# A convolution stage's norm coefficients: Newton steps on VectorE, or a power on GpSimd

**Profile.** How to read it: one execution, slowest core, us unless ns; L and a number is a source line. 1 busy time by engine, 2 the same in 40 slices (tenths; PEclk the granted TensorE clock), 3 DMA queues, 4 the chain that set the end, 5 groups by cost and what they waited for, 6 DMA issues and landing times. The chain is left out here.

```text
span 2820.2 us, 37107 instructions
## 1 busy us (share of the span) xinstructions
PE 2715.9 (96%) x13162; PEld 2245.7 (80%) x13162; DVE 1799.1 (64%) x3201; ACT 988.2 (35%) x2030; POOL 108.0 (4%) x65
## 2 busy tenths in 40 slices
PE   7997999999999999999999999999999988899999
PEld 5665788888788888887888888788888876688888
DVE  4888765666766666677666666676666665862221
ACT  3555333333333333333333333333333333442121
POOL 2110000000000000000000000000000000221110
PEclk9998999999999999999999999999999998999999
DMA  5320322222122222222222222222222214000000
GB/s 128 75 60 32 105 75 82 74 97 97 53 96 84 81 75 82 75 82 71 80 75 97 96 83 82 68 83 75 82 79 77 84 58 158 1 23 23 30 23 31
DMA packets 55465, 206.65 MB, mean 73 GB/s; under 512 B 6784, under 2 KB 7168, under 8 KB 53312
## 3 DMA queue, kind: packets, MB, share of 16 engines
q1 hardware_dynamic: 54976, 204.74, 22.4%
q10 hardware_dynamic: 384, 0.52, 0.1%
HBM read 196.85 MB, written 8.39 MB: 73 GB/s over the span
## 5 line engine op out<-in xcount | busy, mean ns | idle before, releaser
L837 PE MATMUL at_proj<-qr_xhi,at_whi 128*128 128x512 f32 x1536 | 617.2, 402 | 9.2 <-DVE qr_xlo L247 5.8
L839 PE MATMUL at_proj<-qr_xhi,at_wlo 128*128 128x512 f32 x1536 | 602.3, 392 | 0.0
L838 PE MATMUL at_proj<-qr_xlo,at_whi 128*128 128x512 f32 x1536 | 601.0, 391 | 0.0
L996 ACT CAST at_ohi<-at_ov 128x512 fp32r<-128x512 f32 x128 | 75.0, 586 | 848.2 <-PE at_ov L1240 848.2
L837 PEld LDWEIGHTS at_proj<-qr_xhi,at_whi 128*128 128x128 f32 x1536 | 290.2, 189 | 67.0 <-issue 4.8
L839 PEld LDWEIGHTS at_proj<-qr_xhi,at_wlo 128*128 128x128 f32 x1536 | 289.7, 189 | 63.8
L838 PEld LDWEIGHTS at_proj<-qr_xlo,at_whi 128*128 128x128 f32 x1536 | 290.8, 189 | 56.5
L1258 PE MATMUL at_out<-at_wohi,at_ohi 128*128 128x512 f32 x1008 | 311.6, 390 | 4.0 <-DVE at_wolo L1106 3.0
L1258 PE MATMUL at_out<-at_wohi,at_olo 128*128 128x512 f32 x1008 | 311.4, 390 | 0.0
L1258 PE MATMUL at_out<-at_wolo,at_ohi 128*128 128x512 f32 x1008 | 311.3, 390 | 0.0
L1113 DVE TENSOR_TENSOR h<-h,at_out 128x1024 f32 (+1 forms) x126 | 152.8, 1213 | 210.3 <-PE at_out L1258 210.3
(11 more groups left out here) (269 smaller groups left out, 3987.6 us busy)
## 6 DMA issues: line engine op xcount, KB each, us to landing
at_wstage<-in_w_qkv_dram SPq DMA_DIRECT2D x192, 512.0 KB, 3.6
at_ostage<-in_w_o_dram SPq DMA_DIRECT2D x128, 512.0 KB, 4.5
cv_x<-in_x_dram SPq DMA_DIRECT2D x32, 512.0 KB, 6.4
out_dram<-h SPq DMA_DIRECT2D x15, 512.0 KB, 2.7
fn_w_lo_raw<-in_w_t_dram SPq DMA_DIRECT2D x8, 512.0 KB, 8.6
fn_qka_lo_raw<-in_qka_t_dram SPq DMA_DIRECT2D x5, 512.0 KB, 12.5
fn_w_lo_raw<-in_dft_fwd_dram SPq DMA_DIRECT2D x4, 512.0 KB, 7.9
shared_raw<-in_a_route_dram SPq DMA_DIRECT2D x1, 544.0 KB, 3.6
```

Of the source, the lines that this page charges most:

```text
L837: pe.matmul(proj[:, j % 2, :], hi[:, w], x_hi[:, k, :], start=(k == 0), stop=False)
L838: pe.matmul(proj[:, j % 2, :], hi[:, w], x_lo[:, k, :], start=False, stop=False)
L839: last = pe.matmul(proj[:, j % 2, :], lo[:, w], x_hi[:, k, :], start=False, stop=(k == KT - 1))
```

**Old kernel.**

| what | value |
|---|---|
| time, median of 3 runs | 2813.33 us (2813.25 to 2821.99) |
| the profiled execution, its span | 2820.2 us |
| mean granted TensorE clock | 0.984 |
| TensorE (PE) busy | 2715.9 us, 96% |
| VectorE (DVE) busy | 1799.1 us, 64% |
| ScalarE (ACT) busy | 988.2 us, 35% |
| GpSimd (POOL) busy | 108.0 us, 4%, 65 instructions |

**Computes.**

```python
def groupnorm1(x, gamma, beta):
    m = jnp.mean(x, axis=(1, 2), keepdims=True)
    v = jnp.mean((x - m) ** 2, axis=(1, 2), keepdims=True)
    xn = (x - m) * jax.lax.rsqrt(v + EPS)
    return xn * gamma[None, :, None] + beta[None, :, None]
h = conv1d(x, conv_in_w, stride=1, pad=3)              # x: 16 x 64 x 2048, h: 128 channels
h = jax.nn.gelu(groupnorm1(h, gn1_w, gn1_b), approximate=False)
h = conv1d(h, dw_w, stride=2, pad=2, groups=H) + dw_b[None, :, None]
h = conv1d(h, pw_w)
h = jax.nn.gelu(groupnorm1(h, gn2_w, gn2_b), approximate=False)
...
h = h + attention(layernorm(h))                         # layernorm: (x - m) / sqrt(v + eps), by rows
```

**Modification.**

`var` stays on VectorE. The inverse root becomes one `tensor_tensor` with `pow` and an exponent tile of -0.5 on GpSimd, and scale, the product with the mean, and shift follow there. `coef` is now raised by GpSimd, and `middle` waits for it before it overwrites the mean. The four columns of the first quarter's row coefficients move to GpSimd whole.

```diff
+def root_of(pool, y, v, exponent):
+
+    return pool.tensor_tensor(y, v, exponent, ALU.pow)
...
-    def first_coefficients(self, dve):
-
-        link = Links(dve, self.norm, 1)
-        dve.wait_ge(self.moments, self.MOMENTS)
-        link(dve.tensor_scalar(self.var[:, :], self.around[:, :], 1.0 / L, EPS, ALU.mult, ALU.add))
-        rsqrt(dve, self.rstd[:, :], self.var[:, :], self.tmp[:, :], link)
-        dve.tensor_tensor(self.shift[:, :], self.minus[:, :], self.rstd[:, :], ALU.mult)\
-           .then_inc(self.norm, self.LINKS - link.n)
+    def first_coefficients(self, pool, exponent):
+
+        link = Links(pool, self.norm, 1)
+        pool.wait_ge(self.moments, self.MOMENTS)
+        link(pool.tensor_scalar(self.var[:, :], self.around[:, :], 1.0 / L, EPS, ALU.mult, ALU.add))
+        link(root_of(pool, self.rstd[:, :], self.var[:, :], exponent))
+        pool.tensor_tensor(self.shift[:, :], self.minus[:, :], self.rstd[:, :], ALU.mult)\
+            .then_inc(self.norm, self.LINKS - link.n)
...
+                def coefficients(it):
+
+                    link = Links(pool, root, (it - 1) * ROOT_LINKS + 1)
+                    gamma_beta = ch[:, 1:5].rearrange("p (n c) -> p n c", c=2)
+                    if early(it, 2):
+                        pool.wait_ge(root, 1)
+                        pool.wait_ge(rest_loaded, 48)
+                    pool.wait_ge(chain, it * CHAIN_LINKS)
+                    if not early(it, 4):
+                        pool.wait_ge(gelu2, it - 3 if not isinstance(it, int) else min(it - 3, NB))
+                    link(root_of(pool, rstd[:, :], var[:, :], exponent[:, 0:2]))
+                    link(pool.tensor_tensor(scale[:, :], gamma_beta[:, :, 0], rstd[:, :], ALU.mult))
+                    link(pool.tensor_tensor(tmp[:, :], mean[:, :], scale[:, :], ALU.mult))
+                    assert link.n == ROOT_LINKS
+                    pool.tensor_tensor(shift[:, :], gamma_beta[:, :, 1], tmp[:, :], ALU.subtract).then_inc(coef, 1)
...
                 def body(it, par, on):
                     if early(it, 1):
                         split_in(0, 0)
+                    if not early(it, 2):
+                        coefficients(it - 1)
                     if on(-1):
-
-                        if not early(it, 2):
-                            pool.wait_ge(coef, it - 1)
                         split_in(it + 1, 1 - par)
+                    if from_end(it) == 5:
+                        rows.first_coefficients(pool, exponent[:, :])
...
                     link = Links(dve, chain, (it - 1) * CHAIN_LINKS)
                     dve.wait_ge(mean_mm, 2 * it - 1)
+                    if not early(it, 2):
+                        dve.wait_ge(coef, it - 1)
                     dve.tensor_copy(mean[:, :], sp[:, 0:2])
...
                 def tail(it):
 
-                    link = Links(dve, chain, (it - 1) * CHAIN_LINKS + MIDDLE_LINKS)
-                    gamma_beta = ch[:, 1:5].rearrange("p (n c) -> p n c", c=2)
                     dve.wait_ge(mean_mm, 2 * it)
-                    if not early(it, 4):
-                        dve.wait_ge(gelu2, it - 3 if not isinstance(it, int) else min(it - 3, NB))
-                    link(dve.tensor_scalar(var[:, :], sp[:, 0:2], EPS, None, ALU.add))
-                    rsqrt(dve, rstd[:, :], var[:, :], tmp[:, :], link)
-                    link(dve.tensor_tensor(scale[:, :], gamma_beta[:, :, 0], rstd[:, :], ALU.mult))
-                    link(dve.tensor_tensor(tmp[:, :], mean[:, :], scale[:, :], ALU.mult))
-                    assert link.n == CHAIN_LINKS - MIDDLE_LINKS
-                    dve.tensor_tensor(shift[:, :], gamma_beta[:, :, 1], tmp[:, :], ALU.subtract).then_inc(coef, 1)
+                    dve.tensor_scalar(var[:, :], sp[:, 0:2], EPS, None, ALU.add).then_inc(chain, 1)
...
                     if on(1) or on(3):
                         middle(it)
-                    if from_end(it) == 5:
-                        rows.first_coefficients(dve)
                     if on(2):
                         taps(it - 2, par, (3, 4))
```

More of the change, by code:

```diff
@@ L279, in conv_stage @@
         dummy = sb("cv_dummy", [P, 1])
+        exponent = sb("cv_exponent", [P, QB])
         st = [sb(f"cv_st{n}", [P, 4, 6]) for n in range(2)]
@@ L295, in conv_stage @@
         head_done = [sem(f"cv_head_done{n}") for n in range(2)]
-        chain = sem("cv_chain")
+        chain, root = sem("cv_chain"), sem("cv_root")
         mean_mm = sem("cv_mean_mm")
@@ L303, in conv_stage @@
         MIDDLE_LINKS = 3
-        CHAIN_LINKS = MIDDLE_LINKS + 1 + RSQRT_LINKS + 2
+        CHAIN_LINKS = MIDDLE_LINKS + 1
+        ROOT_LINKS = 3
         DW_LINKS = DW - 1
@@ L366, in _ @@
                 pool.memset(g[:, :, GW - 1:GW], 0.0).then_inc(pads, 1)
+                pool.memset(exponent[:, :], -0.5).then_inc(root, 1)
                 constants(pool, ident, ones_mean, filled)
```

**Effect.** Run time went down by 0.57%.

| what | before | after |
|---|---|---|
| median | 2816.73 us (5 runs, 2813.25 to 2821.99) | 2802.37 us (5 runs, 2798.97 to 2803.58) |
| ratio, 95% interval | | 0.9943 [0.9932, 0.9953] |
| span of the profiled execution | 2820.2 us | 2797.9 us |
| TensorE busy, 60 to 180 us | 113.45 of 120 us | 118.29 of 120 us |
| VectorE busy, 60 to 180 us | 105.74 of 120 us | 91.48 of 120 us |

By the ratio the kernel is 16 us faster (13 to 19).

What follows compares the result with a forecast made beforehand. The prediction took the loop's cycle through var, shift, first tap and other taps as the bound, with TensorE capping the gain. 9 us from the loop plus 2 to 3 us from the rows gave 2802 us, range 2796 to 2828.

Steps and rivals of the forecast that it cites:

- Only the latency of the shift counts, not VectorE's freed time: Convolution's steady loop: VectorE is freed of some 2.7 us, but the first tap still waits for the shift.
- GpSimd needs some 2 us against 2.7 us, the power 0.5 to 1 us of them: Norm's small steps: power estimated from a 223 ns cast, three further steps with hand-over about 1 us.
- The step shortens by 0.7 us, until TensorE is full; 13 steps make 9 us: Convolution loop: shorter cycle, capped by TensorE's waits for GELU and deviations, 0.69 us an iteration; about 13 iterations.
- The first quarter's row coefficients give 2 to 3 us more: End of the stage: VectorE loses a chain as long as the loop's, of which 2 to 3 us count.
- A sum of 11 to 12 us: Whole kernel: 9 us from the loop plus 2 to 3 us from the first quarter's rows.
- 2802 us: Expected kernel time, range 2796 to 2828 us; chance 0.53 for faster by over 0.3%.
- A power of 3 us would make the kernel slower, near 2829 us: Loop's power on GpSimd: at 3 us, latency 4 us and each cycle 1.2 us longer; slower had chance 0.23.

**Why the prediction was right.**

The main cause is the shorter way from the variance to the shift (the last of the norm's coefficients, for which ScalarE waits): 2.91 us after var began before the change, 1.84 us after it. It gave 8.5 of the 14.4 us between the medians, in 13 steps of the loop that went from 13.85 to 13.19 us, at a granted clock of 1.00 in both kernels. Moving the norms alone gave the same steps and a ratio of 0.9957 [0.9943, 0.9971]. The other 6 us lie outside these steps, and their cause stays open.

- *Only the latency of the shift counts, not VectorE's freed time.* Right, for the loop. With the power computed four times the kernel was 21 us slower than before although VectorE was just as free; with 2.45 us of other work put on VectorE it kept the loop's gain, with VectorE busier than before.
- *GpSimd needs some 2 us against 2.7 us, the power 0.5 to 1 us of them.* Right, a little high: from the end of var to the end of the shift it took 1.68 us, the power 0.70 us.
- *The step shortens by 0.7 us, until TensorE is full; 13 steps make 9 us.* Right: 0.65 us a step, 8.5 us, though the shift came 1.07 us earlier. The matmuls' waits for the GELU of h and for the deviations are gone and TensorE is busy 118.29 us in 120. That it is now TensorE which sets the step is read from this share; no run shortened the shift further.
- *The first quarter's row coefficients give 2 to 3 us more.* Not shown either way. Moved alone they gave 0.5 us, between 3.4 us faster and 2.3 us slower; added to the norms they gave 1.6 us by the medians, with overlapping intervals. The prediction priced them by their length on VectorE. What it left out is that GpSimd computes them beside VectorE's taps: moved alone, the power of four columns took 1.95 us there, and ScalarE waited 0.85 us for the result, against 0.79 us before. In the changed kernel the power began 0.50 us before the taps, took 1.01 us, and ScalarE did not wait.
- *A sum of 11 to 12 us.* Too small: the medians differ by 14.4 us, the ratio says 13 to 19. The sum has nothing for what the norms' coefficients do in the four times that they are made behind the loop. With the norms moved alone, the end of the stage was 3.3 us shorter, but that is one trace against another, and executions of one kernel lie up to 11 us apart. Nor was it tried how much of the end is TensorE's granted clock. From 215 to 310 us it fell to its lower level, 1.2 GHz (0.50 in five-microsecond stretches), in both kernels, each time after stretches in which TensorE waited; from the last of the 13 steps to attention's first addition to h its mean was 0.88 before and 0.92 after, 0.92 with the rows alone and 0.89 with the norms alone. The clock over the whole run does not explain the gain: at the same mean of 0.986 the kernel before took 2816.16 to 2819.34 us in eight executions and the changed one 2802.37 and 2802.72 us in two.
- *2802 us.* The measured 2802.37 us is nearer than the sum deserves, by luck: the forecast was counted from 2813.33 us, the median of three executions, and five gave 2816.73 us. The base was 3.4 us too low and the gain 2 to 3 us too small. The range of 2796 to 2828 us left room for a slower kernel too.
- *A power of 3 us would make the kernel slower, near 2829 us.* Right in kind: with 3.02 us of power it took 2835.98 us. That is 21 us more than before, where 16 us had been forecast; the 13 steps took 16 us more than before, as forecast, and the end of the stage, left out again, some 3 us.

**What to carry to other kernels.**

When a chain of tiny instructions sits on a loop's cycle, count its latency and not the busy time that it takes off an engine: moving it to a slower, idle engine pays if that engine has the result earlier, and up to the point where the next engine is full. Look at what runs beside the chain in its new place: the same power of four columns took 1.01 us where VectorE's two-input taps began half way through it, and 1.95 us where they had begun before it. Do the same before adding filler work to test an engine's load, and test a part of a change inside the whole as well as alone: its neighbours may differ.

**What the runs showed of the hardware.**

A two-input VectorE instruction and a two-input GpSimd instruction can hold each other up. With small two-input steps (two columns) placed beside GpSimd's split, its one instruction per step for the low halves of the input, one of them took 2.30 us instead of 0.16 us and ended with the split. The other way round, GpSimd's power of four columns took 1.95 us when it began 0.22 us after VectorE's taps, against 1.01 us when it began 0.50 us before them; in the second case the product behind it took 0.69 us and ended with the first tap. The statistics, with one input, ran at 2.45 to 2.47 us beside the split, as fast as elsewhere. The Trainium skill's page "SBUF — State Buffer", section "Who interferes with whom", states this as an exclusive lock on a shared pair of ports: a VectorE instruction with two SBUF inputs contends with a GpSimd one that reads SBUF, and a VectorE instruction with at most one SBUF input outside the two-port modes doesn't contend. The traces agree for the split, 2.30 us against 0.16 us and 2.45 us against 2.47 us. For the power of two columns they show no such thing: small two-input steps ran beside it at 0.16 us, and it took 0.70 us with them as without. No kernel here was made to measure the power of four columns with nothing beside it.
